# First expert pass of a four-layer graph network: dense neighbour sums in two float32r halves in place of three bf16 parts

**Trace summary.** One profiled execution on the slowest core, in us unless ns is written; L12 is line 12 of the kernel. 1 busy time (PEld: TensorE's weight loads), 2 busy tenths in 40 slices (PEclk: granted clock), 3 DMA queues, 4 the chain that ended last, 5 costly groups with the idle time before them and its releaser, 6 DMA issues. The chain is left out here.

```text
span 6701.6 us, 135063 instructions
## 1 busy us (share of the span) xinstructions
PE 6063.7 (90%) x45213; PEld 4731.4 (71%) x45213; DVE 4015.8 (60%) x11366; ACT 2465.4 (37%) x6423; POOL 2526.3 (38%) x2577
## 2 busy tenths in 40 slices
PE   3999968999999799999979999987888886999999
PEld 1555544666666688888868888875666664989888
DVE  6787843444444466666646666656777775545544
ACT  3555531222222233333334444442322222544444
POOL 0000010000000477777657777747777774000000
PEclk6999989999999899999989999995555555999999
DMA  5444434222222466666656666645555555777776
GB/s 144 129 125 125 120 120 148 88 87 88 88 85 74 138 187 186 186 187 186 174 165 191 194 191 189 192 133 148 148 149 149 147 149 144 254 233 243 247 248 226
DMA packets 656148, 1072.28 MB, mean 160 GB/s; under 512 B 246273, under 2 KB 481573, under 8 KB 653410
## 3 DMA queue, kind: packets, MB, share of 16 engines
q1 hardware_dynamic: 461282, 498.86, 24.5%
q0 software_dynamic: 147392, 438.33, 23.6%
q10 hardware_dynamic: 46784, 126.44, 5.3%
HBM read 897.40 MB, written 166.00 MB: 159 GB/s over the span
## 5 line engine op out<-in xcount | busy, mean ns | idle before, releaser
L567 POOL DMA_INDIRECT ring<-parts,src_idx x1664 | 1625.6, 977 | 653.3 <-issue 468.0
L1103 ACT ACTIVATE strong<-hid,s_b 128x128 f32<-128x128 f32 x2352 | 671.6, 369 | 1061.8 <-PE hid L1212 635.7
L567 POOL DMA_INDIRECT ring<-rows_yh,src_idx x832 | 827.9, 995 | 316.4 <-issue 236.2
L2695 PE MATMUL agg_ps<-worked,halved 128*128 128x448 f32 x4060 | 865.6, 370 | 16.3 <-DVE halved L2922 12.1
L2695 PEld LDWEIGHTS agg_ps<-worked,halved 128*128 128x128 f32 x4060 | 759.6, 190 | 79.5 <-issue 12.3
L1212 PEld LDWEIGHTS hid<-agg,big 128*128 128x128 f32 x6272 | 740.1, 192 | 40.4 <-issue 35.4
L1212 PE MATMUL hid<-agg,big 128*128 128x128 f32 x6272 | 757.1, 276 | 0.0
L1200 PE MATMUL y<-big,strong 128*128 128x256 f32 x3136 | 736.2, 383 | 2.7 <-issue 2.7
L1200 PEld LDWEIGHTS y<-big,strong 128*128 128x128 f32 x3136 | 583.4, 190 | 81.5 <-issue 3.5
L2845 ACT CAST worked<-staged 128x1344 fp32r<-128x1344 f16 x294 | 385.7, 1313 | 370.0 <-PE agg_ps L2695 344.6
L2931 DVE CAST worked<-staged 128x1792 fp32r<-128x1792 f16 x294 | 320.4, 1094 | 306.3 <-PE agg_ps L2695 291.6
(11 more groups left out here) (454 smaller groups left out, 9954.1 us busy)
## 6 DMA issues: line engine op xcount, KB each, us to landing
staged<-adj SPq DMA_DIRECT2D x294, 784.0 KB, 4.8
sheets<-adj SPq DMA_DIRECT2D x74, 784.0 KB, 4.3
adj<-big ACTq DMA_DIRECT2D x7, 5488.0 KB
adj<-acc ACTq DMA_DIRECT2D x7, 5488.0 KB
relb<-rel_rows ACTq DMA_DIRECT2D x106, 256.0 KB
ring<-parts,src_idx POOLq DMA_INDIRECT x1664
big<-adj SPq DMA_DIRECT2D x24, 784.0 KB, 4.8
parts<-cut SPq DMA_DIRECT2D x98, 192.0 KB, 1.9
```

The costliest lines, as they stand in the source:

```text
L567: nc.gpsimd.indirect_dma_start(ring[:, k, 0:YH] if edge_net else ring[:, k, :], None, table, bass.IndirectOffsetOnAxis(ap=src_idx[:, i * R ...
L1103: ins = nc.scalar.activation(s["strong"][:, e % 2, j, :], p["hid"][:, bank_at, j * P:(j + 1) * P], ACT.Relu, bias=self.w["s1_b"][:, e, j:j ...
L2695: ins = nc.tensor.matmul(ps[:, 0:HALF_COLS], rows_in[:, c, k * per + s, :], sheet[:, s * HALF_COLS:(s + 1) * HALF_COLS], start=(k == first ...
```

**Old kernel.**

| | us |
|---|---|
| median of 3 runs | 6704.06 |
| lowest and highest | 6702.11, 6715.09 |
| the profiled execution | 6703.36 |
| its span | 6701.6 |

**Task.**

```python
h = jnp.maximum(_layernorm(x), 0.0)                 # x: output of the first layer
h = h @ W_in + b_in                                 # 128 -> 256
for l in range(3):
    agg = segment_sum(h[src], dst) / deg            # sum over the edges into each node
    logits = concat([h, agg]) @ router_W[l] + router_b[l]
    vals, idx = top_k(logits, 2); gates = softmax(vals)
    weak = relu(agg @ weak_W[l] + weak_b[l])        # 4 weak experts
    sh = relu(agg @ strong_W1[l] + strong_b1[l])    # 4 strong experts, 256 -> 512 -> 256
    strong = sh @ strong_W2[l] + strong_b2[l]
    moe = sum(gate_dense * [weak, strong])
    h = h + sigmoid(h @ conf_W[l] + conf_b[l]) * moe
```

**Change tried.** Every edit serves one new form of the dense products of the expert pass.

- The first layer also makes two float32r halves of each normed row: `high` (a copy of h2 rounded to float32r, on ScalarE behind `cut0`) and `low` (h2 less high, on VectorE ahead of `left`), and stores them to a new table `halves128`, 1 KB a row. The bf16 parts are still made.
- Units have 14 products in place of 21, each 128x128 float32r weights and 448 float32r columns.
- The float16 sheets are widened to float32r in a ring of three parts of 1792 columns: VectorE widens the first four blocks of unit n+1 when TensorE's order reaches the ninth product of unit n, ScalarE the last three blocks of unit n at the place where unit n begins.
- The rows are no longer resident: the halves of the seven blocks of a unit (896 KB) are loaded with each sheet, for each of the 14 halves of targets anew, through a ring of three.
- The stage before loads rows and sheets of units 0 and 1 in place of all row parts; unit 2 is loaded ahead of the experts' weights, the others behind them.
- Some buffers of the expert pass move into `big`.

```diff
-                    by_act = Results(sem["act_result"], "sums_in h_t_sb deg_root norm_root h_row cut0 cut1")
+                    by_act = Results(sem["act_result"], "sums_in h_t_sb deg_root norm_root h_row cut0 high cut1")
...
+                            sp.dma_start(halves128[nodes, :].rearrange("(b p) d -> p b d", p=P),
+                                         both[:, 0:nb, :, :].bitcast(FP).rearrange("p b c d -> p b (c d)")).then_inc(rows_out, 16)
...
                             m.need(by_act, "cut0")
+                            m.need(by_act, "high")
+                            m.done("low", nc.vector.tensor_tensor(both[:, 0:nb, 1, :], h2[:, 0:nb, :],
+                                                                  both[:, 0:nb, 0, :].bitcast(FP), ALU.subtract))
                             m.done("left", nc.vector.tensor_tensor(left[:, 0:nb, :], h2[:, 0:nb, :], cut[:, 0:nb, 0, :],
                                                                    ALU.subtract))
...
                             m.done("cut0", nc.scalar.copy(cut[:, 0:nb, 0, :], h2[:, 0:nb, :]))
+                            m.done("high", nc.scalar.copy(both[:, 0:nb, 0, :], h2[:, 0:nb, :]))
...
+        def early_counts(staged, rows_ring):
+            for n in range(EARLY):
+                yield (rows_ring[:, n % ROW_UNITS, :, :, :].bitcast(FP), unit_halves(n % UNITS))
+                yield (staged[:, n % SHEETS, :], unit_counts(n))
...
+                        def load_rows(n):
+                            if n >= ROW_UNITS:
+                                sp.wait_ge(multiplied, n - ROW_UNITS + 1)
+                            sp.dma_start(rows_ring[:, n % ROW_UNITS, :, :, :].bitcast(FP), unit_halves(n % UNITS)
+                                         ).then_inc(sem[f"rows{n % ROW_UNITS}"], 16)
+
                         def load_sheet(n):
-                            g, k = divmod(n, UNITS)
                             if n >= SHEETS:
-                                sp.wait_ge(multiplied, n - SHEETS + 1)
...
+                                sp.wait_ge(worked_a, n - SHEETS + 1)
+                                sp.wait_ge(worked_b, n - SHEETS + 1)
+                            sp.dma_start(staged[:, n % SHEETS, :], unit_counts(n)).then_inc(sem[f"sheet{n % SHEETS}"], 16)
...
-                        for n in range(SHEETS):
+                        for n in range(EARLY, ROW_UNITS):
+                            load_rows(n)
                             load_sheet(n)
...
-                            for n in range(SHEETS, halves * UNITS):
-                                if unit_step[n - SHEETS] == i:
+                            for n in range(ROW_UNITS, units):
+                                if unit_step[n - ROW_UNITS] == i:
                                     load_sheet(n)
+                                    load_rows(n)
...
+                        def widen(n):
+                            lo, hi = FIRST_BLOCKS * HALF_COLS, per * HALF_COLS
+                            wait_sheet(act, n)
+                            if n:
+                                act.wait_ge(made_a, n)
+                            nc.scalar.copy(worked[:, (2 * n + 1) % WORKED_PARTS, 0:hi - lo], staged[:, n % SHEETS, lo:hi]
+                                           ).then_inc(worked_b, 1)
...
+                        def widen(n):
+                            hi = FIRST_BLOCKS * HALF_COLS
+                            wait_sheet(dve, n)
+                            if n >= 2:
+                                dve.wait_ge(multiplied, n - 1)
+                            nc.vector.tensor_copy(worked[:, 2 * n % WORKED_PARTS, 0:hi], staged[:, n % SHEETS, 0:hi]
+                                                  ).then_inc(worked_a, 1)
...
-                                ins = nc.tensor.matmul(ps[:, g % 2, 0:HALF_COLS], normed_rows(b, b + 1)[:, 0, c, :],
-                                                       sheet[n % SHEETS][:, at:at + HALF_COLS], start=(m == 0),
-                                                       stop=(m == products - 1), skip_group_check=True)
...
+                                if at == 0:
+                                    pe.wait_ge(worked_a, n + 1)
+                                    if n >= EARLY:
+                                        pe.wait_ge(sem[f"rows{n % ROW_UNITS}"], 16 * ((n - EARLY) // ROW_UNITS + 1))
+                                if at == of_part:
+                                    pe.wait_ge(worked_b, n + 1)
...
+                                ins = nc.tensor.matmul(ps[:, g % 2, 0:HALF_COLS], rows_ring[:, n % ROW_UNITS, b % per, c, :],
+                                                       worked[:, (2 * n + second) % WORKED_PARTS, col:col + HALF_COLS],
+                                                       start=(m == 0), stop=(m == products - 1), skip_group_check=True)
```

More of the change, by code:

```diff
@@ L54 @@
 SHEETS = 4
-ROWS_IN_ACC = 33
+ROW_UNITS = 3
+WORKED_PARTS = 3
+EARLY = 2
 AHEAD = 3
@@ L2068, in first_layer @@
                 cut = part("cut", [P, 4, PARTS, D], B16)
+                both = part("both", [P, 4, 2, D], FR)
                 col = part("col", [P, 7, 4])
@@ L2188, in _ @@
                                     load_edges(b)
-                        sp.wait_ge(rows_out, 48 * halves)
+                        sp.wait_ge(rows_out, 64 * halves)
                     @block.gpsimd
@@ L3071, in counted_pass @@
                 ps = tmp.enter_context(psum("counted_ps", [P, 2, 512]))
-                own_sheets = tmp.enter_context(sbuf("sheets", [P, SHEETS - 1, 2 * sheet_words], F16))
-                sheet = [own_sheets[:, k, :] for k in range(SHEETS - 1)]
-                sheet.append(big[:, 1, rows_at * PARTS * D // 2:rows_at * PARTS * D // 2 + sheet_words].bitcast(F16))
+                worked = tmp.enter_context(sbuf("worked", [P, WORKED_PARTS, FIRST_BLOCKS * HALF_COLS], FR))
                 names = ["added", "finished", "block_in", "block_out", "pe_result", "act_result", "dve_result",
                          "pe_late", "act_late", "dve_late", "small_loaded", "large_loaded", "down_loaded",
-                         "fold_pe", "fold_act", "fold_dve", "fold_own", "multiplied"]
-                names += [f"sheet{k}" for k in range(SHEETS)]
+                         "fold_pe", "fold_act", "fold_dve", "fold_own", "multiplied", "made_a", "worked_a", "worked_b"]
+                names += [f"sheet{k}" for k in range(SHEETS)] + [f"rows{k}" for k in range(ROW_UNITS)]
                 with phase(nc, bank, *names) as (block, sems):
@@ L3081, in counted_pass, with wait_sheet @@
                     multiplied, added = sem["multiplied"], sem["added"]
+                    made_a, worked_a, worked_b = sem["made_a"], sem["worked_a"], sem["worked_b"]
                     work.bind(sem, bufs, True)
+                    units = halves * UNITS
+                    def wait_sheet(eng, n):
+                        if n >= EARLY:
+                            eng.wait_ge(sem[f"sheet{n % SHEETS}"], 16 * ((n - EARLY) // SHEETS + 1))
                     def step(i, works, at_place):
@@ L3137, in _, with widened @@
                     def _(act):
-                        over(act, lambda i, j: None)
+                        def widen(n):
[5 more added lines that the diff above has]
+                                           ).then_inc(worked_b, 1)
+                        def widened(i, j):
+                            for n in begun.get((i, j), ()):
+                                widen(n)
+                        over(act, widened)
                     @block.vector
                     def _(dve):
+                        def widen(n):
[5 more added lines that the diff above has]
+                                                  ).then_inc(worked_a, 1)
+                        def widened(i, j):
+                            for n in halfway.get((i, j), ()):
+                                if n + 1 < units:
+                                    widen(n + 1)
+                            sums_in(i, j)
                         def sums_in(i, j):
@@ L3151, in _ @@
                         first_round()
-                        over(dve, sums_in)
+                        widen(0)
+                        over(dve, widened)
                     @block.tensor
@@ L3422, in gnn_kernel @@
                     work = Layer1In(1, w, w_in, b_in)
-                    with ExitStack() as tmp:
-                        far_sums(parts128[1], tmp, rows_in=list(counted_rows()))
-                    counted_pass(work, load_experts(l, w))
+                    with ExitStack() as own:
+                        rows_ring = own.enter_context(sbuf("rows_ring", [P, ROW_UNITS, per, 2, D], FR))
+                        staged = acc[:, 1, 0:SHEETS * per * HALF_COLS // 2].bitcast(F16).rearrange("p (k n) -> p k n", k=SHEETS)
+                        with ExitStack() as tmp:
+                            far_sums(parts128[1], tmp, rows_in=list(early_counts(staged, rows_ring)))
```

(1 more changed line is left out.)

72 lines of the change are left out of this document (38 added, 34 removed).

**Forecast.** TensorE was taken to bound the expert pass. -108.0 - 4.2 - 3.4 + 4 + 14.5 + 3.3 + 2 = -91.8 us, from 6704 to 6612 us, range 6583 to 6655.

**After the run.** Change in run time: -1.3%.

The changed kernel takes 6621.58 us (median of 4 runs, 6618.59 to 6624.72), the kernel before, beside it, 6706.44 (6702.11 to 6715.09): a ratio of 0.9871, with a 95% interval of 0.9857 to 0.9885. That is 85 us less. The forecast was 6612.

| stretch | before, us | after, us | difference | forecast |
|---|---|---|---|---|
| start to the last copy of `agg` in the first layer (L2488; after, L2501) | 951.6 | 979.7 | +28.1 | +14.5 |
| from there to the next stage's first DMA | 20.2 | 23.0 | +2.8 | +3.3 |
| far edges, to the pass's first DMA | 57.7 | 51.8 | -5.9 | -4.2 |
| from there to the first product | 5.0 | 2.2 | -2.8 | -3.4 |
| first product to last product | 1145.0 | 1039.7 | -105.4 | -102 |

The account below looks back on a forecast made before the run.

Parts of the forecast that it names:

- What bounds the kernel: In the expert pass only TensorE's work counts, as it is busy for 200.00 of every 200 us.
- part 1, the products: Expert pass: 1372 float32r products at 205.7 ns replace 2058 bf16 ones at 189.6 ns, -108.0 us.
- Rival A: Expert pass: float32r products cost no more than bf16 ones, 189.6 ns; time 6590 us, chance 0.12.
- Part 2, the casts: Expert pass: widening counts on VectorE and ScalarE hides beside TensorE, 0.9 us left at `down0`; 2 us in all.
- Rivals C and D: Expert pass, respectively: late loads or casts, 0.3 us per unit, 6641, chance 0.10; every unit's casts fully exposed, 6848, chance 0.05.
- Part 3, the stream: Expert pass: sheets and rows, 1.72 MB per unit at 158 GB/s, arrive in time; cost 0, at most 10 us.
- Part 4, the beginning: Around the expert pass's start: shorter load -4.2 us, earlier first product -3.4, TensorE's stall for the fourth unit's rows +4.
- The load ahead of the pass: Stage before the expert pass: 1.38 MB less to load at 326 GB/s, -4.2 us.
- Part 5, the first layer: First layer: `high` and `low` lengthen TensorE's idle gap by 1.32 or 1.1 us in twelve halves, +14.5 us.
- rival B: First layer: longer gaps throw TensorE to half clock, 12 us more, time 6624 us, chance 0.10.
- the likeliest case: Whole kernel: the steps as summed, 6612 us, own range 6600 to 6624, chance 0.63.
- The last half: End of the first layer: `high`, `low` and one more store have no cover, +3.3 us.

Follow-up runs that it names:

- filled_gap: The changed kernel with 12 throwaway products put ahead of TensorE's wait for window 14 of each group in the first layer: 6623.86 us, ratio 0.9873.
- low_late: The changed kernel with only the subtraction `low` moved behind `cut2` in the first layer, `high` left in place: 6602.31 us, ratio 0.9840.

**Why the prediction was right, and where it was not.**

**What bounds the kernel; part 1, the products.** Right. The pass is as long as its products make it, 10.91 us a unit, and float32r costs 204 ns a product, measured by adding 686 of them (205.7 was taken). Rival A has fallen. The Trainium skill's formula (TensorE: Matmul & The Clock Gate, Wait — 56ns, not 53.3ns?), 189.2 ns, holds for the bf16 form here and is 7% low for float32r; the measurement decides.

**Part 2, the casts.** Right: taken at 2 us, TensorE's idle time in the steady pass is 0. The row of ScalarE's relu0 was the right one to look at: one cast fits with 1.09 us to spare (0.9 was forecast), and with two TensorE stops there and nowhere else. Rivals C and D have fallen.

**Part 3, the stream.** Right: 174 to 179 GB/s (1.72 MB in 10.9 us is 158, and the block's own rows come to it), no stall behind the first step.

**Part 4, the beginning.** The mechanism of the stall was right and its size was not: 1.53 us in place of 4. The side of the load came out by two errors that cancel: SP came 2.4 us sooner and the rows took 2.4 us longer to land, so they were there 26.4 us into the phase for 26 forecast. The side of TensorE was too short: it came 2.2 us later than forecast to the fourth unit, since its first product was 0.6 us late and the start of the pass ran at half clock (granted 0.50 from 1054.55 to 1061 us). The load ahead of the pass gave 5.9 in place of 4.2; no run here tells why. The two errors point to the same side and make 4 us.

**Part 5, the first layer.** Here the sum failed, by 13.6 us. The step "VectorE resumes 1.32 us later, and TensorE idles for that much more" held, at 1.19 and 0.95 us a half. What failed is that nothing else was counted. I saw the one long gap of before, with the half clock behind it, and put it into the bounds ("at some 2 us each, six times: 12 us") and into rival B, at a chance of 0.10, because gaps of 1.63 us had no such effect. What is left above the undisturbed halves for it is 12.0 us, just B's sum, if in more places and at less each; TensorE's busy time and filled_gap put it at 15 to 16. And the row itself, had two of the three parts in it: its gap of 3.37 us, where its neighbours have 1.0, was a pause of ScalarE at the same place of the half, 2.24 us long, as the timeline of ScalarE in the kernel before has it:

```profile
596.46 0.82 ACT L2468 ACTIVATE big<-counts_ps 128x784 f16<-128x784 f32 x1 [2.24 <-PE counts_ps L2357]
```

The change made the stop at that place longer, and pauses fell into it four times in place of one. So the time, 6621.6, lies inside the own range of the likeliest case but nearer to B's 6624 than to 6612, and it got there by B's mechanism, offset by 6 us of small gains, most of them in the pass and ahead of it. That these gains stood against the loss in the first layer is luck.

**The last half.** Right: +2.8 for +3.3.

**What stays open.** Why TensorE's signal comes late, so that ScalarE pauses. TensorE goes on with the next matmuls meanwhile; whether the product of the window really ends late, or only its signal, the trace does not tell. At 251 to 253 us of the kernel after the profile shows no transfer of weight beside it (DMA share 0.07 and 0.27, 3 and 7 GB/s) and no work but that of TensorE. The pauses were in windows 10 to 12 of a half. In the two kernels in which `left` comes later one of more than 0.9 us is left in each. No run here told apart whether the others need VectorE's stop, or only the order of instructions that goes with it. Open is also why the undisturbed gaps bring the half clock in some halves and not in others.

**What to carry to other kernels.**

An operation that is put behind the wait of an engine that others wait for is not covered by that wait but added to it: look for the place of the stop, not for the free share of the engine. Before adding work there, try to take the stop away by letting the producer's result lie for two turns: here that was worth 26 us without the change and 53 us with it, against 85 for the change itself. Where one row of the trace shows a long gap with the half clock behind it, count how often the change will make such gaps, and put that into the sum, not only into the range.

**What the runs showed of the hardware that was not expected.**

- Float32r products of 448 columns cost 204 ns each when 686 are added, bf16 ones 189.6.
- There is no single length of gap from which the half clock follows. In the kernel after, gaps of 2.82 us at 439 and 556 us had none behind them and those at 673, 792 and 912 us had; one of 1.95 us at 732 us had it, and one of 1.33 us at 943 us, while the same one in the kernel before, at 917 us, had not; nor had a gap of 1.63 us there. A stretch of 3.4 us at half clock cost a half 0.7 us (60.38 for 59.66) or 1.2 us (58.44 for 57.25), less than the 1.7 us that half of it would be, but the whole 1.7 us in the last (36.17 for 34.49).
- The signal with which TensorE releases ScalarE, 0.01 us behind the matmul's modelled end in the median, came 0.7 to 3.7 us behind it in single windows of low_late and filled_gap (2.79 us at 250.15 us in the kernel after). ScalarE then stands for 1.0 to 3.8 us, with DMA almost idle where it was looked at, at much the same places in different executions.
